# Dispatching to the experts in two parts, with ScalarE copying each unit's weights

### What is the reference?

```python
x = x + tanh(g_xattn[0]) * cross_attention(layernorm(x), ctx)          # stage a, 1 head, 77 keys
x = x + tanh(g_ffn[0])   * moe_relu(layernorm(x))                      # stage b, top 2 of 8, hidden 256
x = x + tanh(g_xattn[1]) * masked_attention(layernorm(x), ctx, ctx)    # stage c, 16 heads
x = x + tanh(g_ffn[1])   * moe_silu_with_shared(layernorm(x))          # stage d, top 2 of 8, hidden 96
# moe_relu
probs = softmax(x @ Wg); top_vals, top_idx = top_k(probs, 2); top_vals /= top_vals.sum(-1)
out = sum over the 2 experts e of top_vals[e] * (relu(x @ W1[e] + b1[e]) @ W2[e] + b2[e])
```

### What was edited?

The 8 groups are dispatched in two parts, groups 0 to 4 and 5 to 7, each with regions and tables of its own: 17 and 13 units, 30 in all. The first part's table is made in the step of stage a that places group 4. Group 7's ranking, the second part's table, the dispatch DMAs of groups 5 to 7 and the rows' and shares' tables run between units of stage b. ACT instead of POOL copies a unit's weights. All weights, those of the last stage too, are split in stage a, in 16 pieces and four staging places. Group 0's gather, add, normalisation, keys and queries for stage c, and group 1's gather, are put between the last units of stage b, and POOL clears the buffer of values.

```diff
+PARTS = ((0, 5), (5, 8))
+UNITS_OF = tuple((g1 - g0) * K + E - 1 for g0, g1 in PARTS)
+FIRST_OF = (0, UNITS_OF[0])
+NUNIT = sum(UNITS_OF)
...
-                    for i in (2 * a.c, 2 * a.c + 1):
-                        if i < NG:
-                            pool_split(q, Group(None, i))
...
+                    for i in range(4 * a.c, min(4 * a.c + 4, NPIECE)):
+                        pool_split(q, i)
+                if w and w.c < 4:
+                    for tile in range(TG * w.c, TG * w.c + TG):
+                        scatter(q, tile)
+                if w and w.c in (4, 5):
+                    for tile in range(4 * TG + 2 * (w.c - 4), 4 * TG + 2 * (w.c - 3)):
+                        scatter(q, tile)
+            unrolled(step, 5, 3)
+            scatter_pad(q, 0)
...
+                if w and w.c == 4:
+                    for part in range(4):
+                        unit_table(v, 0, part)
+            unrolled(step, 5, 3)
...
 def pool_b
-            def weights_of(u):
-                e = q.value_load(unit_expert[0:1, u:u + 1], min_val=0, max_val=E - 1)
-                if u >= 4:
-                    q.wait_ge(b_used, u - 3)
-                q.tensor_copy(unit_w(u), w_all[:, :, bass.ds(e * EXPERT + W12, EXPERT)]).then_inc(b_w_in, 1)
...
+            q.wait_ge(s_scattered[0], 16 * (2 * TG * PARTS[0][1] + 1))
+            q.wait_ge(a_s_ready, NG)
+            q.wait_ge(a_res, NG)
             for u in range(3):
                 rows(u)
             for u in range(2, NUNIT):
+                if u + 1 == FIRST_OF[1]:
+                    q.wait_ge(r_tables, UNITS[1])
+                    q.wait_ge(s_scattered[1], 16 * (2 * TG * (PARTS[1][1] - PARTS[1][0]) + 1))
                 if u + 1 < NUNIT:
                     rows(u + 1)
-                weights_of(u)
-                if u == 5:
+                if u < 14:
+                    scatter(q, TG * PARTS[1][0] + u - 2)
+                if u == 14:
+                    scatter_pad(q, 1)
+                if u == 18:
+                    q.wait_ge(r_tables, LATER)
                     c_prepare["pool"](q)
...
+                if u == 22:
+                    stored(FIRST_OF[1])
+                if 22 <= u < 26:
+                    gather(q, 0, u - 22)
+                if 26 <= u < 30:
+                    gather(q, 1, u - 26)
+                if u == 28:
+                    ln2.pool_rstd(q, Group(None, 0))
+                    ln2.pool_norm(q, Group(None, 0))
...
 def act_b
+            def weights_of(u):
+                for h in range(2):
+                    if u == FIRST_OF[h]:
+                        a_.wait_ge(r_tables, UNITS[h])
+                e = a_.value_load(unit_expert[0:1, u:u + 1], min_val=0, max_val=E - 1)
+                if u >= 4:
+                    a_.wait_ge(b_used, u - 3)
+                a_.activation(unit_w(u), w_all[:, :, bass.ds(e * EXPERT + W12, EXPERT)], ACT.Copy).then_inc(b_w_in, 1)
...
                 if c + 1 < NUNIT:
                     high(c + 1)
+                    weights_of(c + 1)
                 relu(c)
                 hidden_high(c)
...
 def dve_b
+                if c in (0, 1):
+                    choose(v, NG - 1, c)
+                if c == 2:
+                    place(v, NG - 1)
+                if 3 <= c < 7:
+                    unit_table(v, 1, c - 3)
+                if c in (7, 8):
+                    token_rows(v, c - 7)
+                if c == 10:
+                    token_shares(v)
+                if c == 17:
+                    v.wait_ge(r_tables, BIAS[1])
+                    c_prepare["dve"](v, 0)
+                if c == 25:
+                    add_first(v)
+                if c == 26:
+                    ln2.dve_stats(v, Group(None, 0))
+                if c == 28:
+                    ln2.dve_low(v, Group(None, 0), XT)
+                if c == 30:
+                    c_prepare["dve"](v, 1)
...
 def pool_c
-            gather(0)
-            ln2.pool_rstd(q_, Group(None, 0))
-            gather(1)
+            clear_values()
+            add_results(Group(None, 1))
             q_.memset(kb[1].bitcast(F32), 0.0).then_inc(kb_zero, 1)
```

More of the change, by code:

```diff
@@ L149 @@
     NW += _w
[L150 to L156, removed]
+NPIECE = 2 * NG
+WPIECE = WCOL["wd"][1] // NPIECE
+assert WPIECE * NPIECE == WCOL["wd"][1] and WCOL["wg0"][1] <= WPIECE
+CONST = dict(tri=P, expert_of=E, row_in=1, steps=E, upto=E * E, base=2 * E, half=2 * E, half_last=2 * E, experts=E,
+             units=UMAX, rows=UMAX)
 CCOL, NCONST = {}, 0
@@ L255, in flamingo_kernel @@
         s_small = sem("small_weights_loaded")
-        s_dma = [sem("weights_staged0"), sem("weights_staged1")]
+        s_dma = [sem(f"weights_staged{i}") for i in range(4)]
         s_split_hi = sem("weights_high_done")
@@ L526, in flamingo_kernel @@
-        base_now = sb("base_now", [P, E])
-        spread_at = sb("spread_at", [P, 2 * TG, E])
-        tb = {n: sb(f"tb_{n}", [P, E]) for n in ("cnt", "units", "until", "from", "first", "last", "delta")}
+        at_ = sb("at_", [P, K, TG, E])
+        base_now = sb("base_now", [P, 2, E])
+        spread_at = sb("spread_at", [P, TG, E])
+        tb = {n: sb(f"tb_{n}", [P, E]) for n in ("cnt", "units", "until", "from0", "from1", "first", "last", "delta")}
         tb_i = sb("tb_i", [P, 2, E], I32)
@@ L538, in flamingo_kernel @@
[L538 to L543, removed]
+        tu = {n: sb(f"tu_{n}", [P, UMAX, E]) for n in ("is", "a", "b")}
@@ new lines, in flamingo_kernel, with xn_of_group, stage_of @@
+        tr = {n: sb(f"tr_{n}", [P, UMAX]) for n in ("a", "b")}
+        t3 = sb("t3", [P, UMAX * 3, E])
+        t65 = sb("t65", [P, K, 5 * TG])
+        pad_f, pad_rows, pad_zero = sb("pad_f", [P, 1]), sb("pad_rows", [P, 2], I32), sb("pad_zero", [32, D])
+        def xn_of_group(g):
+            return xn_first[:, g] if g < 5 else xn_last[:, g - 5]
+        def stage_of(i):
+            k = i % 4
+            if k < 2:
+                return stage[:, k, :]
+            return xn_last[:].rearrange("p g t d -> p (g t d)")[:, (k - 2) * WPIECE:(k - 1) * WPIECE]
@@ L580, in sp_a, with part_of, scatter, scatter_pad @@
                     sp.dma_start(bias_in[:], biases).then_inc(s_const, 16)
[L581 to L586, removed]
-        sp_parts.append(sp_a)
-        ROUTED = tuple((g,) for g in range(NG))
-        def routed_with(u):
-            return next(((k, c) for k, c in enumerate(ROUTED) if c[-1] == u.c), (None, None))
+                for i in range(4 * g, min(4 * g + 4, NPIECE)):
+                    if i >= 4:
+                        sp.wait_ge(s_split, i - 3)
+                    sp.dma_start(stage_of(i), weights[:, i * WPIECE:(i + 1) * WPIECE]).then_inc(s_dma[i % 4], 16)
+        sp_parts.append(sp_a)
+        def part_of(g):
+            return int(g >= PARTS[1][0])
+        def scatter(q, tile):
+            g, t = tile // TG, tile % TG
+            if t == 0:
+                q.wait_ge(r_rows, g + 1)
+            for k in range(K):
+                q.indirect_dma_start(
+                    out=x_units, out_offset=bass.IndirectOffsetOnAxis(ap=x_rows[:, k, tile:tile + 1], axis=0),
+                    in_=xn_of_group(g)[:, t, :].bitcast(I32), in_offset=None).then_inc(s_scattered[part_of(g)], 16)
+        def scatter_pad(q, h):
+            q.wait_ge(r_tables, PAD[h])
+            q.indirect_dma_start(out=x_units, out_offset=bass.IndirectOffsetOnAxis(ap=pad_rows[0:32, h:h + 1], axis=0),
+                                 in_=pad_zero[:].bitcast(I32), in_offset=None).then_inc(s_scattered[h], 16)
         def pool_a(q):
@@ L597, in pool_a @@
             q.wait_ge(r_zero, 1)
[L599 to L606, removed]
             def step(a, m, t, u, w):
@@ new lines, in prefix @@
+        def prefix(pe, g):
+            pe.wait_ge(r_both, g + 1)
+            if g:
+                pe.wait_ge(r_rows, g)
+            o = pre_bank(g)
+            pe.matmul(o, tri_bf[:], both[:], start=True, stop=False, skip_group_check=True)
+            for i in range(TG):
+                ins = pe.matmul(o[:, (i + 1) * E:(TG + 1) * E], ones_bf[:],
+                                both[:, i, :].unsqueeze(1).broadcast_to([P, TG - i, E]), start=False,
+                                stop=(i == TG - 1), skip_group_check=True)
+            ins.then_inc(r_at, 1)
@@ L728, in step @@
                 if a:
-                    for i in (2 * a.c, 2 * a.c + 1):
-                        if i < NG:
-                            act_split(a_, Group(None, i))
+                    for i in range(4 * a.c, min(4 * a.c + 4, NPIECE)):
+                        act_split(a_, i)
                 if t:
@@ new lines, in choose, with wide @@
+        def choose(v, g, part):
+            tiles = slice(g * TG, g * TG + TG)
+            pick, tmp, rest, best = ru["pick"][:], ru["tmp"][:], ru["rest"][:], rc[:]
+            rankb = rank[:].unsqueeze(1).broadcast_to([P, TG, E])
+            def wide(t):
+                return t.unsqueeze(2).broadcast_to([P, TG, E])
```

(199 more changed lines are left out.)

420 lines of the change are left out of this document (159 added, 261 removed).

### What did one profiled run look like?

The page is one execution under the profiler, slowest core; times in us unless marked ns, Lnnn a source line. Parts: engine busy times, 40 slices in busy tenths (PEclk is TensorE's granted clock), DMA queues, the critical chain, the costliest instruction groups (busy, mean ns, idle before and its releaser), DMA issues.

```text
span 689.0 us, 11173 instructions
## 1 busy us (share of the span) xinstructions
PE 528.7 (77%) x3666; PEld 413.6 (60%) x3666; DVE 494.7 (72%) x1295; ACT 339.1 (49%) x558; POOL 327.8 (48%) x330
## 2 busy tenths in 40 slices
PE   4867666404889993107899999999985899999996
PEld 3656454203677772005676777777764677888884
DVE  2977778561878994304778888888787679988885
ACT  3322321102867770003677777777663465555552
POOL 3436677776788833486767877842202100000000
PEclk9556865555999997556899999999998899999998
DMA  5401111113245532133342542451300000000001
GB/s 171 122 26 55 57 49 47 49 53 116 67 150 160 165 114 94 48 88 108 87 118 73 138 136 70 124 132 37 91 2 1 0 2 16 16 17 15 15 16 30
DMA packets 34296, 49.56 MB, mean 72 GB/s; under 512 B 6257, under 2 KB 21634, under 8 KB 34242
## 3 DMA queue, kind: packets, MB, share of 16 engines
q1 hardware_dynamic: 28274, 34.44, 17.1%
q0 software_dynamic: 5968, 14.44, 7.2%
HBM read 29.77 MB, written 19.09 MB: 71 GB/s over the span
## 4 chain that ended last, share of the span: by engine, by line
PE 50%; DVE 18%; POOL 15%; issue 7%; DMA 5%; ACT 3%; POOLq 1%; SPq 0%; DVEq 0%; ACTq 0%
PE psum L431 7%; PE psum L433 7%; PE psum L432 7%; POOL x_by_expert L602 5%; PE psum L1517 5%; DMA b_x<-x_by_expert,unit_rows 3%; PE psum L1532 3%; DVE c_mx L1684 3%; DVE c_sm L1690 2%; PE psum L1905 2%; PE psum L1507 2%; POOL xh L1821 2%; POOL rstd L348 2%; PE psum L677 2%; PE psum L658 2%
## 5 line engine op out<-in xcount | busy, mean ns | idle before, releaser
L1627 ACT ACTIVATE c_pt<-psum 77x512 f32<-77x512 f32 x128 | 74.6, 585 | 45.8 <-PE psum L1517 45.3
L1517 PE MATMUL psum<-ident,c_pf 128*77 128x128 f32 x512 | 76.6, 285 | 0.3 <-ACT c_pt L1627 0.3
L431 PE MATMUL psum<-xh,w_all 128*128 128x512 f32 (+1 forms) x168 | 71.5, 426 | 1.4 <-DVE xl L392 1.4
L602 POOL DMA_INDIRECT x_by_expert<-xn_all,x_rows x64 | 62.4, 975 | 18.9 <-issue 18.9
L1632 ACT ACTIVATE c_pf<-c_sm,zero_col,exp_scale 128x616 f32<-128x616 f32 x64 | 57.4, 897 | 22.4 <-DVE c_sm L1690 22.0
L1517 PEld LDWEIGHTS psum<-ident,c_pf 128*77 128x77 f32 x512 | 59.3, 151 | 14.7 <-issue 9.4
L433 PE MATMUL psum<-xh,w_all 128*128 128x512 f32 (+1 forms) x168 | 67.7, 403 | 0.0
L432 PE MATMUL psum<-xl,w_all 128*128 128x512 f32 (+1 forms) x168 | 67.6, 402 | 0.0
L347 POOL TENSOR_SCALAR vpe<-mv 128x4 f32<-128x4 f32 x32 | 7.5, 234 | 124.6 <-DVE mv L339 66.2
L1684 DVE TENSOR_REDUCE c_mx<-psum 128x8 f32<-128x616 f32 x64 | 50.7, 792 | 16.2 <-PE psum L1508 15.6
L1690 DVE TENSOR_TENSOR c_sm<-psum,c_mx 128x616 f32<-128x616 f32 x64 | 51.2, 800 | 6.5
(11 more groups left out here) (257 smaller groups left out, 1409.3 us busy)
## 6 DMA issues: line engine op xcount, KB each, us to landing
w_all<-c_q_spread SPq DMA_DIRECT2D x24, 256.0 KB
y_by_unit<-b_yo SPq DMA_DIRECT2D x23, 256.0 KB, 3.1
c_q_spread<-w_all SPq DMA_DIRECT2D x8, 512.0 KB, 3.6
ctxg<-in_ctxT SPq DMA_DIRECT2D x16, 156.0 KB, 3.1
c_k_spread<-w_all SPq DMA_DIRECT2D x8, 312.0 KB, 2.2
stage<-in_weights SPq DMA_DIRECT2D x8, 280.0 KB, 3.0
x_all<-in_x SPq DMA_DIRECT2D x8, 256.0 KB, 2.9
out_dram<-x_all SPq DMA_DIRECT2D x8, 256.0 KB, 2.3
```

Of the source, the lines that this page charges most:

```text
L431: pe.matmul(o, wh, h, start=start, stop=False)
L602: q.indirect_dma_start(out=x_units, out_offset=bass.IndirectOffsetOnAxis(ap=x_rows[:, k, t:t + 1], axis=0), in_=xn_all[:, g, t % TG, :].bi ...
L1517: ins = pe.transpose(bank[2 + q % 2][0:S2, j * P:(j + 1) * P], pf1[:, h % 2, (q % 2) * HQ + j, :], ident[:])
L1627: a_.activation(pt[:, q % NC4, :], bank[2 + q % 2][0:S2, :], ACT.Copy).then_inc(pt_done, 1)
```

### What were the times without the change?

| what | us |
|---|---|
| median of 3 runs (lowest, highest) | 691.87 (690.09, 692.24) |
| the profiled execution | 690.83 |
| its span | 689.0 |
| busy PE / DVE / ACT / POOL | 528.7 / 494.7 / 339.1 / 327.8 |
| POOL's share of the chain that ended last | 15% |
| dispatch DMAs (L602), 64 of them, busy on POOL | 62.4 |
| window 180 to 200: PE / DVE / ACT / POOL busy | 16.60 / 15.55 / 13.85 / 18.16 |
| tables on DVE between stages a and b, from and to | 139.59, 147.31 |
| POOL's clear of one key buffer (L1849) | 4.27 |
| POOL's two adds for a group (L1835, L1838), twice each | 1.05, 1.27 |

### Did it help?

New time over old: 0.9877, so faster.

| | before | after |
|---|---|---|
| median of 3 runs (lowest, highest), us | 691.87 (690.09, 692.24) | 681.98 (681.87, 684.84) |
| span of the profiled execution, us | 689.0 | 680.2 |
| busy PE / DVE / ACT / POOL, us | 528.7 / 494.7 / 339.1 / 327.8 | 552.4 / 512.8 / 383.8 / 314.9 |

The ratio of after to before is 0.9877, with a 95% interval of 0.983 to 0.9924: faster by 1.2%.

A forecast was written before the change was run, and what follows sets the result against it. Bounds before: POOL's dispatch DMAs ahead of the units, then POOL fetching and adding results before the second attention. Earlier start -17, units +47, tail -28 sum to +2, so 694 us, range 680 to 708.

The forecast's parts named there:

- The start of the units: End of the first attention: 24 fewer dispatch DMAs save 30 us, less tables and weight splits; units start about 17 us earlier.
- first tables inside the attention: In the first attention's last steps: the first part's tables cost about 7 us on DVE.
- more weight splits: Early on POOL: twice as many weight pieces are split, costing some 6 us, only estimated.
- ACT would become the limit: In the expert units: ACT's 3.0 us plus 1.06 for the weights' copy, with gaps and register load 4.6 us per unit.
- 4 us for the tables: Between the units: DVE's second tables add some 4 us.
- 152 us for the units: Expert units: 30 x 4.6 + 10, and some 4 for tables, make 152 us, 47 more than before.
- filling and draining: Around the expert units: some 10 us on top of the units' own time, before and after the change.
- The strongest way to the other side: Expert units: ACT back to back at 4.1 us per unit, tables vanish in gaps, about 677 us; faster had chance 0.38.
- The way to the second attention: Behind the last units: group 0 is prepared during them, leaving about 32 us of POOL work instead of 60, 28 saved.
- its five items: POOL's work behind the units: clears 7.5, two rounds of adds 9.2, norm 3, gathers 10, a landing 3.6 us.
- The three terms of the sum: Whole kernel: earlier unit start -17, longer units +47, shorter tail -28, together +2 us.
- The two sides: Whole kernel: savings at head and tail against dearer units nearly cancel; 0.2 us per unit is worth 6 us.

### Why was the prediction right or wrong?

**The main cause.** The kernel became 9.9 us faster (691.87 to 681.98) because two shortened stretches outweigh seven more units. In the traces the first unit's rows landed 15.6 us earlier (146.8 for 162.4 us), the way from the last unit to the free-running second attention fell by 31.0 us (62.6 to 31.6), and the units with their tables took 37.4 us more (139.2 for 101.8). The second stretch is the largest gain: with group 0's gather, add, normalisation and queries put back behind the units, the kernel took 711.4 us. And it needs ACT's copy to pay: with POOL copying the weights in the otherwise changed kernel it took 705.35 us, while ACT's copy alone in the kernel before gave 687.56 us for 690.77.

**The start of the units: near in size.** The forecast was 17 us earlier, from 24 dispatch DMAs less at 1.26 us each, minus first tables inside the attention (7) and more weight splits (6, estimated). It was 15.6. The tables ran for 6.8 us there, and the step that they stand in came 4.6 us later than before, with 19.7 us of weight splits on POOL ahead of it for 10.8. These would make 18.8 us. Another 3 are lost, and POOL is no longer the limit at the end: it stands idle for 10.5 us ahead of the last four dispatch DMAs, until DVE, behind its tables, has the next group's statistics.

**The units: wrong, and with it the direction.** The step that failed was that ACT would become the limit at 4.6 us per unit, from 3.0 us of old work, 1.06 of copy, and half a microsecond of gaps and register load; that gave +47 us and a slower kernel, 694 us. The copy cost what was said, 1.05 us. The gaps were not there, and ACT was not the limit. ACT's timeline of the changed kernel, one unit from copy to copy:

```profile
198.53 0.58 ACT L1336 ACTIVATE xh<-psum 128x512 fp32r<-128x512 f32 x1
199.01 1.05 ACT L1362 ACTIVATE w_all<-w_all 128x1024 fp32r x1
199.96 1.25 ACT L1346 ACTIVATE b_hr<-psum,unit_bias 128x512 f32<-128x512 f32 x2
201.25 1.06 ACT L1353 ACTIVATE xh<-b_hr 128x1024 fp32r<-128x1024 f32 x1
202.22 0.58 ACT L1336 ACTIVATE xh<-psum 128x512 fp32r<-128x512 f32 x1
```

Three of the four later lines start about 0.1 us before the record of the one ahead ends (199.01 against 198.53 + 0.58). The other one, which reads what the pair ahead of it wrote, starts 0.04 us behind it. The register load leaves no gap in front of the copy. From 198.53 to 202.22 are 3.69 us, the pace of the units, 0.9 us under the forecast's 4.6. The Trainium skill, ScalarE: Activation LUTs, What ACT_TABLE_LOAD costs, states that back-to-back ACTIVATEs overlap by about 93 ns; this trace agrees, with 0.10 us. Nor did ACT hold the units back. In the changed kernel with POOL copying the weights, in a stretch without tables or dispatch (249 to 260), the units came every 3.66 to 3.69 us too, with ACT busy for 8.44 of 11 us and PE for all 11. At the granted clock of 1.00 (2.4 GHz) 3.68 us is PE's own pace: the chain there has 12 matmuls that start 0.23 us apart and two groups of four turns, 0.44 us each group, without a gap. ACT's copy just fits into it.

From the first result's copy to the last are 120.5 us. 29 spacings of 3.68 are 106.7; the last ones are shorter (-3.4, read from the run with group 0's start put behind the units), DVE's tables lengthen the first seven (31.0 for 25.8, +5.3), the early keys two (+4.1), and group 0's early start the last nine (37.3 for 29.7, +7.6). The forecast had 4 us for the tables and nothing for the other two. So against its 152 us for the units the 139.2 come from three differences: 28 us less for the price of a unit (0.9 x 30), 13 more for the steps put between the units (17.0 for 4), and some 2 more for filling and draining. That 681.98 us lies inside the stated range of 680 to 708 is luck: by this sum, without the 13 us that the forecast did not have, it would be near 669.

**Why the pace fell below the old 4.1 us.** The strongest way to the other side was said to be that ACT runs back to back and keeps the old pace of 4.1 us, for about 677 us (its terms add up to 675). ACT did run back to back, but at 3.68 us, since the old pace was not ACT's. In the kernel before it was set by a round through POOL. The chain that ended last has it:

```profile
218.78 0.76 POOL b_w L1206
219.78 2.12 POOL w_all L1226
222.05 5.37 DMA b_x<-x_by_expert,unit_rows
227.47 0.66 PE psum L1239 x4
...
235.19 0.76 POOL b_w L1206
```

POOL's copy (L1206) waits until PE has freed a place of the ring of four. Behind it stands a split of the last stage's weights (L1226), then the gather of rows, and PE waits for these rows. A round takes 16.41 us for four units, 4.10 each, and DVE has no step in this chain from 200 to 240 us. Two runs agree, each with one of the two steps out of the round. With ACT copying the weights in the kernel before, the units came every 3.68 us wherever ACT had no split of its own. With POOL copying in the changed kernel, which has no splits there, they came every 3.66 to 3.69 us in the three units where POOL had no dispatch DMAs. So it was the copy and the split together that held the rows back, and the change takes away both.

POOL's copy also held DVE up in the kernel before, though not on that chain:

```profile
215.11 1.04 POOL L1206 CAST w_all<-w_all 128x1024 fp32r x1 [0.50 <-PE psum L433]
215.63 1.59 DVE L1329 TENSOR_TENSOR xl<-b_hr,xh 128x1024 fp32r<-128x1024 f32 x1
```

DVE's subtraction ends 1.07 us after POOL's copy, and so takes 1.59 us for 1.22. In the two-part kernel POOL has dispatch DMAs between the units and DVE has tables, and there a copy on POOL costs far more: an added POOL copy of 128x896 that nothing reads made the changed kernel 703.14 us, a memset of the same size 690.79. The copy is 0.08 us longer than the memset, 2 us in 28 of them; the other 10 of the 12.3 us between the two runs come with POOL's reading of SBUF. Up to the seventh unit DVE instructions that the copy holds account for the whole loss of 4.35 us; the rest was not followed step by step. Of the memset's own 8.8 us, 1.5 go with two held DVE instructions and 4.4 with a single unit, whose rows came late and whose matmuls then ran at a granted clock of 0.50; how much is POOL's mere time was not separated. How the weights copy's own 23 us split was not measured.

**The way to the second attention: right in its mechanism, a little low.** Forecast were 28 us saved, by adding up POOL's work behind the units to 32 us (its five items, 7.5, 9.2, 3, 10 and 3.6, make 33.3); measured 31.0, with 31.6 us left. In the chain the same items fill these 31.6 us: POOL's clears, adds, normalisation and gathers and one landing. The forecast counted from the landing of the last store; POOL starts the clears nearly 3 us before it, so that about 29 us remain from there, where it was 60.

The three terms of the sum were -17, +47 and -28, and came out at -15.6, +37.4 and -31.0. The two sides were said to nearly cancel; they do not, since a unit costs 3.68 us and not 4.6.

### What carries over to other kernels?

An added instruction on an engine that runs back to back costs its pitch in the timeline, start to start, and not its duration plus a gap; read the pitch from a stretch where the engine is busy, before multiplying it by the number of units. Here the 128x1024 copy on ACT has a record of 1.05 us and a pitch of 0.95. An old pace belongs to what sets it: follow the chain that ended last once round before carrying the pace over. When a stage is cut in two, its own cost may well rise (24 us here without the early start): look for what the first half lets start early, and for which engine must be freed so that it can. A copy on POOL that stands ahead of a gather of rows, or beside a full DVE, should be moved to ACT when ACT has the time.

### What did the runs show of the hardware?

A POOL copy, which reads SBUF, held up DVE instructions with two inputs in SBUF, large and small: beside POOL's copy of a unit's weights the 128x1024 subtraction took 2.39 us for 1.22, and beside the idle copy an instruction on one element per partition took 1.52 us for 0.16 and ended with the copy. A POOL memset did not hold up such an instruction. In the changed kernel's timeline the subtraction takes 1.23 us twice while it overlaps a memset of 4.29 us:

```profile
213.38 1.23 DVE L1393 TENSOR_TENSOR xl<-b_hr,xh 128x1024 fp32r<-128x1024 f32 x1 [0.50 <-ACT xh L1353]
213.74 4.29 POOL L1964 MEMSET c_kb<- 128x4992 f32 x1
217.07 1.23 DVE L1393 TENSOR_TENSOR xl<-b_hr,xh 128x1024 fp32r<-128x1024 f32 x1 [0.52 <-ACT xh L1353]
```

The Trainium skill, SBUF — State Buffer, Who interferes with whom, states that a DVE instruction with two SBUF inputs contends with a GpSimd instruction that reads SBUF and not with one that only writes it; these runs agree, with 1.52 for 0.16 us beside a copy and 1.23 us under a memset.

A memset is not without effect on DVE, though: with the idle memsets of 0.87 us on POOL a conversion of 128x13 elements with a single input took 0.95 us for 0.17 and ended with the memset.
